# Vision tower with routed experts: convolution in split fp32r, row sums from the exponentials, expert codes loaded ahead of the tile loop

### What is the reference?

```
gray  = einsum('bchw,c->bhw', x, GRAY)               # 8 images, 256 x 256
edges = conv(gray, scharr 3x3, two filters, SAME)     # then |.| summed over both, / 2
h = edge;  a = layernorm(h)
# attention block: 16 heads of 16, window of 125
attn = softmax(Q K^T / sqrt(16) + mask);  attn_out = attn @ V
a = a + attn_out @ wo.T * ls1;  a = a + ffn(layernorm(a)) * ls2;  h = h + a
# experts: 16 of hidden width 128, 4 for each token, and a shared one
h = h + sum_e combine[t, e] * expert_e(layernorm(h)) + shared(layernorm(h))
```

### What was edited?

Gray values, filter bands and halo rows are each split into a high fp32r part and a low remainder; a convolution matmul becomes three fp32r ones, and the halo product one over 67 rows that hold the three combinations at rows 0, 32 and 64. ScalarE makes the high part of the gray values, GpSimd the low one, in front of the halo load, which has six transfers for an image instead of two. The exponentials give row sums through their accumulator; VectorE inverts these in the score layout and spreads them, TensorE transposes them, and VectorE copies them and multiplies. The product with ones is gone. TensorE loads eleven words of six expert codes in front of the tile loop instead of sixteen words of four inside it, and the last dense output, its sum and the first tiles stand in another order.

```diff
-                        pe.matmul(Fb[f][:], band[:, f, dx], gray[:, v, :, dx:dx + D], start=(dx == 0), stop=False)
+                        for n, (left, right) in enumerate(((0, 0), (0, 1), (1, 0))):
+                            pe.matmul(Fb[f][:], bands[:, left, f, dx], gray[:, v, right, :, dx:dx + D],
+                                      start=(dx == 0 and n == 0), stop=False)
...
-                        mm = pe.matmul(Fb[f][:, t * D:t * D + D], halo_band[:, f, t],
+                        mm = pe.matmul(Fb[f][:, t * D:t * D + D], halo_band[:, 1, f, t],
                                        halo[:, v, t],
...
+            def gray_low(i, u):
+                pool.wait_ge(sem["gray_high"], i + 1)
+                pool.tensor_tensor(gray[:, u, 1, :, 1:D + 1], xin[:, u, 0],
+                                   gray[:, u, 0, :, 1:D + 1].bitcast(F32), ALU.subtract).then_inc(sem["gray_ready"], 1)
...
+            def gray_high(i, u):
+                act.wait_ge(sem["gray_part"], 5 * i)
+                act.activation(gray[:, u, 0, :, 1:D + 1], xin[:, u, 0], ACT.Identity).then_inc(sem["gray_high"], 1)
...
-                for part in range(2):
+                for t in range(NT):
+                    for j in range(4):
+                        far = 4 + 2 * j + t
+                        lanes = slice(2 * HD * j, 2 * HD * j + 2 * HD)
+                        src = pT[:, half, j:far + 1:far - j] if t == 0 else pT[:, half, far]
+                        mm = pe.matmul(O[lanes, t * P:T], V[:, u, t, 8 * o + 2 * j + half], src,
+                                       start=(half == 0 and t == 0), stop=(half == 1 and t == 1), skip_group_check=True)
+                if half == 1:
+                    pe.wait_ge(sem["recip_ready"], 6 * i + 3 * o + 2)
                     for t in range(NT):
-                        for j in range(4):
...
+                        spread = inverse[:, t, 8 * o:8 * o + 8].rearrange("p h d -> p (h d)")
+                        mm = pe.transpose(O[:, T + t * P:T + t * P + P], spread, idf[:])
...
                     a = act.activation(prob[:, n % 2, h * keys:h * keys + keys], S[k][:, h * keys:h * keys + keys],
-                                       ACT.Exp, bias=negmax[:, u, n, h:h + 1])
+                                       ACT.Exp, bias=negmax[:, u, n, h:h + 1],
+                                       accum_out=sums[:, u, min(k, 1), head:head + 1])
...
+            def invert(i, u, o):
+                dve.wait_ge(sem["exp_done"], UNITS * i + 6 * (o + 1))
+                heads = slice(8 * o, 8 * o + 8)
+                dve.reciprocal(sums[:, u, :, heads], sums[:, u, :, heads]).then_inc(sem["recip_ready"], 1)
...
+                dve.tensor_copy(inverse[:, :, heads], sums[:, u, :, heads].unsqueeze(3).broadcast_to([P, NT, 8, HD])
+                                ).then_inc(sem["recip_ready"], 1)
...
-                dve.reciprocal(aoT[:, o], O[:, T:2 * T]).then_inc(sem["recip_ready"], 1)
+                dve.tensor_copy(aoT[:, o], O[:, T:2 * T]).then_inc(sem["recip_ready"], 1)
...
-                if p % 2 == 0:
-                    words[p // 2] = pe.value_load(table[0:1, p // 2:p // 2 + 1])
...
-            for n in range(NBLK, BEFORE):
-                dense_hidden(n)
-                dense_out(n - 1)
-            dense_out(BEFORE - 1)
...
+            dense_hidden(BEFORE - 2)
+            words = [pe.value_load(table[0:1, n:n + 1]) for n in range(WORDS // 2)]
+            dense_out(BEFORE - 3)
+            dense_hidden(BEFORE - 1)
+            words += [pe.value_load(table[0:1, n:n + 1]) for n in range(WORDS // 2, WORDS)]
             turn_tiles(0)
+            dense_out(BEFORE - 2)
             turn_tiles(1)
...
+                if p == 0:
+                    dense_out(BEFORE - 1)
```

More of the change, by code:

```diff
@@ L54 @@
 DUOS = TILE_MAX // 2
-WORD = 4
-WORDS = TILE_MAX // WORD
+WORD = 6
+DUOS_OF_WORD = WORD // 2
+WORDS = -(-TILE_MAX // WORD)
 GELUS = 3
@@ L59 @@
 FIRST_LATE = 8
+GRAY_AT = 2
 EARLY_LOW, MID_LOW = 5, 12
@@ L70 @@
 UNITS = 3 * NG
+HALO = 67
 STAGES = """
-x_loaded0 x_loaded1 halo_loaded0 halo_loaded1 halo_band_loaded filter_loaded const_a const_b memset_done pool_carrier dve_carrier ones_set
-gray_first gray_part gray_ready band_part band_ready conv_done abs_ready h_ready
+x_loaded0 x_loaded1 halo_loaded0 halo_loaded1 halo_band_loaded filter_loaded const_a const_b memset_done pool_carrier dve_carrier v_cleared
+gray_first gray_part gray_high gray_ready band_part band_high band_ready conv_done abs_ready h_ready
 stats1 mv1 vars1 root1 x1_ready xhat_ready
@@ L142, in build @@
             xin = sb("xin", [P, 2, NCH, NT, D], until=phase)
-            gray = sb("gray", [P, 2, NT, D + 2], until=phase)
-            halo = sb("halo", [3, 2, NT, D], until=phase)
+            gray = sb("gray", [P, 2, 2, NT, D + 2], F32R, phase)
+            halo = sb("halo", [HALO, 2, NT, D], F32R, phase)
             edge = sb("edge", [P, 2, NT, D], until=phase)
@@ L164, in build @@
             prob = sb("prob", [P, 2, 512], until=phase)
+            with ExitStack() as first_filters:
+                band = sb("band", [P, 2, 3, P], until=first_filters)
+                halo_tap = sb("halo_tap", [HALO, 2, NT, P], until=first_filters)
             pT = sb("pT", [P, 2, 12, P], until=phase)
@@ L172, in build @@
             pattern = sb("pattern", [P, D], until=phase)
-            sb("between", [P, 3142], until=phase)
+            sums = sb("sums", [P, 2, NT, HEADS], until=phase)
+            inverse = sb("inverse", [P, NT, HEADS, HD], until=phase)
+            bands = sb("bands", [P, 2, 2, 3, P], F32R, phase)
+            halo_band = sb("halo_band", [HALO, 2, 2, NT, P], F32R, phase)
+            sb("between", [P, 3142 - 512 - 2560], until=phase)
             x1 = sb("x1", [P, 2, NT, D], until=phase)
@@ L339, in load_halo @@
                 for t in range(NT):
-                    row = gray[(0, P - 1)[t]:(1, P)[t], u, 1 - t, :]
-                    shifts = bass.AP(tensor=row.tensor, offset=row.offset, ap=[row.ap[0], [1, 3], [1, D]])
-                    sp.dma_start(halo[:, u, t], shifts).then_inc(halo_loaded[u], 16)
+                    for at_part, part in ((0, 0), (32, 1), (64, 0)):
+                        row = gray[(0, P - 1)[t]:(1, P)[t], u, part, 1 - t, :].bitcast(F32)
+                        shifts = bass.AP(tensor=row.tensor, offset=row.offset, ap=[row.ap[0], [1, 3], [1, D]])
+                        sp.dma_start(halo[at_part:at_part + 3, u, t].bitcast(F32), shifts).then_inc(halo_loaded[u], 16)
             load_x(0, 0)
@@ L350, in _ @@
                 for f in range(2):
-                    sp.dma_start(halo_band[:, f, t, col:col + 1],
-                                 scharr[f, 0, dy:dy + 1, :].rearrange("a d -> d a")
-                                 ).then_inc(sem["halo_band_loaded"], 16)
+                    for row in (0, 32, 64):
+                        sp.dma_start(halo_tap[row:row + 3, f, t, col:col + 1],
+                                     scharr[f, 0, dy:dy + 1, :].rearrange("a d -> d a")
+                                     ).then_inc(sem["halo_band_loaded"], 16)
             for dst, src in first_constants[:5]:
@@ L426, in _ @@
             pool.sem_inc(sem["base_ready"], CREDIT_LOW)
-            pool.memset(halo_band[:], 0.0).then_inc(sem["memset_done"], 1)
-            pool.memset(gray[:], 0.0).then_inc(sem["memset_done"], 1)
-            pool.wait_ge(sem["memset_done"], 2)
+            pool.memset(halo_tap[:], 0.0).then_inc(sem["memset_done"], 1)
+            pool.memset(gray[:].bitcast(F32), 0.0).then_inc(sem["memset_done"], 1)
+            pool.memset(halo[:].bitcast(F32), 0.0).then_inc(sem["memset_done"], 1)
+            pool.wait_ge(sem["memset_done"], 3)
             def make_gray(i, u):
@@ L433, in make_gray @@
                 wait_apart(pool, x_loaded[u], 8 * NCH * (i - u) + 16 * NCH, sem["pool_carrier"])
-                g = gray[:, u, :, 1:D + 1]
                 for c in range(NCH):
                     pool.tensor_scalar(xin[:, u, c], xin[:, u, c], GRAY[c], None, ALU.mult).then_inc(sem["gray_part"], 1)
[L437 to L440, removed]
+                pool.wait_ge(sem["gray_part"], 5 * i - 2)
+                pool.tensor_tensor(xin[:, u, 0], xin[:, u, 0], xin[:, u, 1], ALU.add).then_inc(sem["gray_part"], 1)
+                pool.wait_ge(sem["gray_part"], 5 * i - 1)
+                pool.tensor_tensor(xin[:, u, 0], xin[:, u, 0], xin[:, u, 2], ALU.add).then_inc(sem["gray_part"], 1)
+            def gray_low(i, u):
+                pool.wait_ge(sem["gray_high"], i + 1)
+                pool.tensor_tensor(gray[:, u, 1, :, 1:D + 1], xin[:, u, 0],
+                                   gray[:, u, 0, :, 1:D + 1].bitcast(F32), ALU.subtract).then_inc(sem["gray_ready"], 1)
             def rope_add(m, t):
@@ L478, in step @@
                     base_bias(i - 1)
+                if gray_next:
+                    gray_low(i + 2, u)
+                if tail:
                     base(i - 1)
```

(87 more changed lines are left out.)

31 lines of the change are left out of this document (14 added, 17 removed).

### What does the profiler show before the change?

The page is one execution under the profiler, slowest core; times in us unless marked ns, Lnnn a source line. Parts: engine busy times, 40 slices in busy tenths (PEclk is TensorE's granted clock), DMA queues, the critical chain, the costliest instruction groups (busy, mean ns, idle before and its releaser), DMA issues.

```text
span 740.8 us, 14047 instructions
## 1 busy us (share of the span) xinstructions
PE 645.6 (87%) x4347; PEld 479.2 (65%) x4347; DVE 478.5 (65%) x1133; ACT 350.5 (47%) x748; POOL 310.7 (42%) x278
## 2 busy tenths in 40 slices
PE   3578899999999999899898989987879999999882
PEld 1254655556556565655566978776668888888772
DVE  2335759588695976859674718576854444438885
ACT  2043525335362443526557567662535555544553
POOL 2370804517144271404336744667621111117773
PEclk9799999999999999999999989998879999999997
DMA  6108080260804306032002003333223555433443
GB/s 188 46 2 276 2 276 2 89 190 2 276 0 160 116 23 211 0 112 72 0 1 94 16 16 114 136 116 141 80 69 111 162 157 157 153 106 89 134 123 112
DMA packets 61757, 76.53 MB, mean 103 GB/s; under 512 B 6872, under 2 KB 54792, under 8 KB 61448
## 3 DMA queue, kind: packets, MB, share of 16 engines
q1 hardware_dynamic: 55560, 59.08, 25.4%
q0 software_dynamic: 6144, 16.79, 6.9%
HBM read 31.75 MB, written 44.04 MB: 102 GB/s over the span
## 4 chain that ended last, share of the span: by engine, by line
PE 50%; DVE 26%; issue 10%; ACT 6%; POOL 4%; DMA 3%; DVEq 0%; SPq 0%; POOLq 0%; ACTq 0%
PE bank L586 21%; PE bank L595 6%; PE bank L712 5%; POOL picked L572 4%; DVE negmax L1361 3%; PE bank L628 3%; PE bank L692 3%; PE bank L599 2%; PE bank L649 2%; PE bank L683 2%; DVE pT L1367 2%; PE bank L896 2%; DVE aoT L1373 2%; DMA picked<-xs,index 2%; DVE root L1274 2%
## 5 line engine op out<-in xcount | busy, mean ns | idle before, releaser
L1036 ACT ACTIVATE prob<-bank,negmax 128x128 f32<-128x128 f32 (+1 forms) x256 | 89.9, 424 | 81.9 <-DVE negmax L1361 81.6
L1367 DVE COPY pT<-bank 128x512 f32<-128x512 f32 x96 | 65.4, 682 | 15.1 <-PE bank L692 15.1
L692 PE MATMUL bank<-idf,prob 128*128 128x128 f32 x384 | 63.3, 288 | 9.9 <-ACT prob L1036 9.4
L1361 DVE TENSOR_REDUCE negmax<-bank 128x2 f32<-128x512 f32 (+1 forms) x96 | 64.7, 680 | 4.6 <-PE bank L683 3.5
L549 POOL DMA_INDIRECT xs<-XR,index x48 | 48.3, 1006 | 30.1 <-DVE index L1540 16.4
L565 POOL DMA_DIRECT2D xs<-tile_y x32 | 17.4, 543 | 99.9 <-issue 99.9
L445 POOL TENSOR_TENSOR qkr<-rcos,rsin 128x512 f32<-128x512 f32 x16 | 20.3, 1270 | 88.7 <-DVE rsin L1327 88.7
L595 PE MATMUL bank<-gray,band 128*128 128x512 f32 x96 | 46.5, 621 | 12.1 <-DVE band L1425 12.1
L692 PEld LDWEIGHTS bank<-idf,prob 128*128 128x128 f32 x384 | 41.1, 142 | 22.7 <-ACT prob L1036 13.2
L572 POOL DMA_INDIRECT picked<-xs,index x48 | 48.7, 1014 | 16.8 <-issue 14.7
L683 PEld LDWEIGHTS bank<-QKT 64*128 64x128 f32 x256 | 35.4, 186 | 30.9 <-issue 30.9
(11 more groups left out here) (196 smaller groups left out, 1724.9 us busy)
## 6 DMA issues: line engine op xcount, KB each, us to landing
xs<-pattern SPq DMA_DIRECT2D x6, 4224.0 KB, 14.8
xt<-xs SPq DMA_DIRECT2D x64, 128.0 KB, 2.1
staged<-in_expertsT SPq DMA_DIRECT2D x17, 384.0 KB, 4.0
xin<-in_x SPq DMA_DIRECT2D x24, 256.0 KB, 6.8
xs<-tile_y POOLq DMA_DIRECT2D x32, 128.0 KB, 2.3
xs<-tile_y SPq DMA_DIRECT2D x32, 128.0 KB, 1.8
result<-Hb SPq DMA_DIRECT2D x16, 128.0 KB, 2.1
xs<-pattern SPq DMA_DIRECT2D x1, 1280.0 KB, 11.0
```

The source lines that it names most:

```text
L692: mm = pe.transpose(TP[n % 2][:, q * P:q * P + P], prob[:, n % 2, q * P:q * P + P], idf[:])
L1036: a = act.activation(prob[:, n % 2, h * keys:h * keys + keys], S[k][:, h * keys:h * keys + keys], ACT.Exp, bias=negmax[:, u, n, h:h + 1])
L1361: dve.tensor_reduce(negmax[:, u, n, 0:heads], S[k][:].rearrange("p (h k) -> p h k", h=heads), AX.X, ALU.max, negate=True).then_inc(sem["ne ...
L1367: dve.tensor_copy(pT[:, n // 3 % 2, 4 * (n % 3):4 * (n % 3) + 4], TP[n % 2][:].rearrange("p (q k) -> p q k", q=4)).then_inc(sem["pT_copied ...
```

### How fast was the old version?

| | |
|---|---|
| median of 3 runs | 737.53 us (736.52 to 737.72) |
| profiled execution | 742.54 us, span 740.8 us |
| mean granted TensorE clock | 0.957 |
| PE busy | 645.6 us (87%) |
| DVE busy | 478.5 us (65%) |
| ACT busy | 350.5 us (47%) |
| POOL busy | 310.7 us (42%) |
| chain of waits, by engine | PE 50%, DVE 26%, issue 10%, ACT 6% |
| chain, conv L595 and L599 | 6% and 2% |
| chain, V and ones L712 | 5% |
| chain, aoT L1373 (reciprocal) | 2% |

### What did the forecast say?

It took the attention part as bound by TensorE, with stretches waiting for VectorE's maximum and ScalarE's exponentials. Gains of 21 + 12 + 3 - 10 + 5 + 2 = 33 us gave 705 us, range 694 to 720.

### What happened to the run time?

Change in run time: -3.5%.

| | before | after |
|---|---|---|
| median | 737.62 us | 711.44 us |
| runs | 736.52 to 743.40 | 709.67 to 714.06 |
| profiled execution, span | 742.54, 740.8 us | 711.65, 709.4 us |
| granted TensorE clock, mean | 0.957 | 0.943 |

The ratio of after to before is 0.9649, 95% interval 0.9611 to 0.9687: 26 us less. The first fence holds rows of the page of after: its totals, then of the costliest groups the exponentials (which answer to the earlier trace rows), the read-outs of their accumulator, and the convolution.

A forecast was written before the change was run, and what follows sets the result against it.

The forecast's parts named there:

- 21 us for the convolution: Attention loop: eleven fp32r matmuls a filter save 1.4 us, 2.8 us an image, about 21 us over seven images.
- 5 us for the row sums: Attention: dropping the product with ones and shortening the reciprocal gain 12 and 3 us; accumulator read-outs give 10 us back.
- 7 us for the tile loop: Expert tiles: no word loads inside the loop saves 5 us; last dense output behind the first pair saves 2 us.
- have slack: Gray values: one more activation and one subtraction for an image lie where their engines have slack.
- 12 + 3 - 10: Row sums: 12 us from TensorE's product with ones, 3 us from VectorE's reciprocal, 10 us given back for read-outs.
- The price of a read-out: Accumulator read-outs behind 256 exponentials: no row priced them; assumed 0.1 to 0.2 us each.
- the 10 us set down for the path: Accumulator read-outs in attention: a quarter of their time assumed on the path, 10 us given back.
- The way to a slower kernel: Row sums: read-outs of 0.2 us, all on the path, take 51 us against 43 us gained: 745 us; slower 0.04.
- The alternation of 3.6 and 3.15 us: Tile loop: pairs that load a word are the longer ones; without it sixteen pairs save 0.35 us each, 5 us.
- The start, no net cost: Kernel start: splitting the filters costs 2 to 3 us, which the first convolution gives back.

### Why was the prediction right in its time and wrong in most of its terms?

The time was forecast as 705 us, between 694 and 720 us, and came out at 711.44 us, against 737.62 us before. The sum behind it, 33 us of gain, was made of terms that missed in both directions: 21 us for the convolution, 5 us for the row sums and 7 us for the tile loop were measured at about 0, 13 and 11 us, each by putting that part back alone (713.13, 724.78 and 722.24 us). So the 26 us of the kernel come from the row sums and the tile loop. The convolution's share is missing above all because TensorE's granted clock fell, which took back what the shorter convolution gave; that the total came out near 705 us, with one term at nothing and the others too small, is luck.

**The convolution, 21 us: this step failed.** The forecast sized TensorE's work rightly. It said 2.8 us less for an image (seven of which make 20 us, not 21), and the stretch from the first convolution matmul to the next scores went from 7.56 to 4.78 us. What failed was the step from there to the kernel's time, which took this for time on the path without a return. With the convolution alone put back the kernel took 713.13 us, ratio to the kernel before 0.9618, against 711.44 us and 0.9649: no difference, to within some 5 us. Two things ate the gain:

- *TensorE's clock.* Behind the convolution TensorE waits for VectorE's chain of small operations (variance, root, normalised rows): 1.50 us instead of 0.42 us in an image, and then 1.00 us instead of 0.81 us for the exponentials. Most of the first difference is the collision told next (without it the wait was 0.54 us in the mean); the second came with the new row sums, as it is 1.0 us with the old convolution too and 0.8 us with the old row sums. Behind this the granted clock falls from 2.4 to 1.2 GHz for some 6 us, where it stayed up before, and three groups of matmuls take 8.14 us instead of 5.22 us. Seven useless matmuls in that gap of each image, and nothing else, brought the kernel from 711.44 to 700.29 us. This is the main cause of the shortfall, and it is shown. How much of the 11 us is the convolution's own is open, since the other parts of the change lower the clock too: its mean over an execution was 0.953 to 0.969 in the kernel before and 0.943 to 0.949 with the change, and came back to 0.955 to 0.969 with the old convolution, to 0.951 to 0.956 with the old row sums, and to 0.964 to 0.968 with the useless matmuls. In the one image in which the clock stayed up both with the old convolution and with the new one without its collision, the new one was 2.7 us shorter (39.69 against 42.40 us), as forecast.
- *A collision that the change brought along.* The forecast put the new subtraction for the low part of the gray values where the engines "have slack". GpSimd does have slack, but the subtraction ran at the same time as VectorE's root chain, and an operation on four columns took 1.17 us instead of 0.16 us. TensorE's wait for that chain came to 7.5 us over five images, and to 2.7 us with the subtraction moved under the convolution; with that one line moved, no work added or taken out, the kernel took 701.75 us. An image at the same clock reading of 0.92 went from 43.4 to 42.6 us in the mean, so of the 10 to 14 us some 5 us are the wait itself (an estimate, 0.8 us in each of six images) and the rest is the clock. The Trainium skill, page "GPSIMD Engine Reference", section 1, says that GpSimd shares its memory interfaces with VectorE and contends with VectorE instructions that run in a 2-port mode or have two inputs in SBUF; the trace agrees, since the operation that grew has two such inputs and started 0.03 us after GpSimd's.

The gains of these two remedies overlap (both shorten the same gap) and were not tried together.

**The row sums, 12 + 3 - 10 = 5 us: right in kind, mis-sized.** With them alone put back the kernel took 724.78 us, so the exchange gives 13 us. The price of a read-out, assumed as 0.1 to 0.2 us, was measured as 0.21 us, and of the 10 us set down for the path 7 to 8 us were found at most: without the accumulator the kernel took 704.11 us, and a part of that is a clock that rose. So the removed product with ones and the shorter reciprocal were worth some 20 us instead of 15 us (an estimate, 13 plus 7 to 8). About 5 us of that came in the last two attention steps, which the forecast had discounted like all others: from the last convolution to the first dense sum it was 93.2 us with the change and 98.2 us with the old row sums. TensorE was busy for 84.7 and 89.9 us of these, so there the work that it no longer did was time. The way to a slower kernel, all read-outs on the path, was far off.

**The tile loop, 5 us inside and 2 us in front: the sum was rather low, the places were wrong.** With it alone put back the kernel took 722.24 us, 11 us more. Inside the loop only 1.2 us came (103.0 against 104.2 us). The alternation of 3.6 and 3.15 us went as forecast, and pairs then mostly followed each other every 3.0 to 3.2 us; but four times, for 5.2 us in all, TensorE waited for the loads of the token tiles, which it had not done before, and that took the gain back. (The forecast's own two numbers differ by 0.45 us, where it put 0.35 us.) In front of the loop, where 2 us were expected, the trace shows 11.6 us. Some 5.7 us of this look like an accident of timing: in that execution a VectorE operation of 256 columns took 6.11 us, against 0.43 us in the median, beside three subtractions of GpSimd's. The remaining 5.9 us are probably TensorE's idle time, which the first pair of tiles now fills; no run shows that apart. The trace also has 3.5 us in the attention, which this part does not touch, so 7 us, which is the forecast, is as well borne out by the trace as 11 us by the medians.

**The start, no net cost: 2.4 us too low.** The first convolution began at 15.9 us instead of 12.1 us and was shorter, but the second one began 2.4 us later than before (53.7 against 51.3 us).

### What carries over to other kernels?

Work taken from TensorE in a chained stretch counts only once what the gap behind it does to its clock has been read from the windows: here a wait that grew by 1.1 us was followed by matmuls that took 2.9 us longer. When a change gives a new operation to an engine with slack, look at which instruction of the neighbour it will run beside, and place it where the neighbour waits. Size each part of a change by putting it back alone, since a sum can be right while its terms are not.

### What did the runs show of the hardware?

- A VectorE operation of four columns took 1.17 us beside a GpSimd subtraction of 1.18 us, and one of 768 columns 6.17 us (0.95 us alone) beside three of GpSimd's that took 5.39 us together. In the kernel before (start us, us):

```profile
527.86 5.39 POOL L541 TENSOR_TENSOR W<-staged,W 128x768 fp32r<-128x768 f32 x3
527.90 6.17 DVE L1604 TENSOR_TENSOR W<-staged,W 128x768 fp32r<-128x768 f32 x1
```

  VectorE began 0.04 us behind GpSimd and ended only when all three were done. In the changed kernel the same subtraction began 0.88 us ahead of GpSimd's and took 0.95 us. A start ahead is not safety, though: with the old tile loop a VectorE operation that takes 0.43 us in the median began 0.41 us ahead of GpSimd's three and took 6.11 us. So small shifts of two starts decide over 5 us, and they differ between kernels with the same code there.
- The read-out of ScalarE's accumulator is an instruction of its own, 0.21 us, half as long as the exponential in front of it (0.43 us in the mean of those of 128 and of 256 columns).
- TensorE's clock stayed at 2.4 GHz in an image with waits of 0.42 and 0.81 us, and fell to 1.2 GHz for some 6 us in one with waits of 1.50 and 1.00 us close together. With the old convolution in the changed kernel it fell for some 4 us in one with waits of 0.4 and 1.0 us. What tips it is more than the length of the first wait, and no run here shows it.
